# Linear attention and a ternary feed-forward layer on one core: GpSimd's wide adds in four pieces, and an output projection in fp32

## The chip, the core and the metric

The kernel runs on one core of a Trainium2 chip. The metric is the device time of one execution in microseconds. Six engines appear in the profile's rows: PE (TensorE's matmuls), PEld (its weight loads), DVE (VectorE), ACT (ScalarE), POOL (GpSimd) and SP (SyncE, which here only issues DMAs).

## What is computed

x has 8 x 1024 rows of 256 numbers in fp32. Cut to what matters:

```python
q = elu(x @ Wq.T + bq) + 1;  k = elu(x @ Wk.T + bk) + 1;  v = x @ Wv.T + bv   # 16 heads of 16
KV = einsum('bhsd,bhsm->bhmd', k, v)
Z  = 1 / (einsum('bhsd,bhd->bhs', q, k.sum(axis=2)) + 1e-6)
attn = einsum('bhsd,bhmd,bhs->bshm', q, KV, Z)
x = layernorm(x + attn @ Wo.T + bo)
h = layernorm(x) * g1 + c1
h = gelu(h @ ternary(w1).T + b1)                 # 256 -> 1024
h = layernorm(h) * g2 + c2
x = layernorm(x + h @ ternary(w2).T + b2)        # 1024 -> 256
```

`ternary` rounds a weight matrix to -1, 0 and 1 times its mean absolute value.

## The kernel before, in words

**Halves.** The 8192 rows are worked in 16 halves of 512 rows (NH = 16); a half has NT = 4 tiles of 128 rows, the 256 columns are EC = 2 chunks of 128, and the 1024 hidden columns HC = 8 chunks. Two halves make one sequence, over which the state KV is summed. Halves 0 and 1 are written out, halves 2 to 11 run in a loop of five laps of two, 12 and 13 are written out again, and 14 and 15 (`a` and `b`) have an order of their own. A half overlaps its neighbours: while PE attends half n, it projects q, k and v of half n + 2, and finishes the second feed-forward product of halves n - 1 and n - 2.

**Order.** Each engine has its own program, written by hand, and runs it strictly in order; semaphores tie the programs together. In a half, PE (lines 661 to 714) does: first chunk of q of half n + 2; `attend` of tiles 0 and 1; a `feed_2`; `attend` of tiles 2 and 3; a `project_kv`; the turning (transposing) of attn; a `project_kv` and the second chunk of q; one `turn_gelu`; `project_o`; three `turn_gelu`; two `project_kv`; the turning of z; a `feed_2`; `sum_state`; and then eight `feed_1` with two `feed_2` and four `turn_gelu` between them.

**Banks.** Matmul outputs go to eight PSUM banks. Three of them (T) rotate over attention, turned tiles, the output projection and turned GELU rows; the k-th use of T may begin when use k - 3 has been read, which `t_drained` counts. `Uses.take` numbers the uses, and each engine that does not take part in a use skips its number.

**Precision.** Products that need more than one fp32r pass split an operand into a high part in fp32r (ScalarE) and a rest (VectorE). For the output projection (`project_o`, line 559) turned attention is split into at_hi (`hi_parts`, line 795) and at_lo (`lo_parts`, line 950), and Wo into wo_hi and wo_lo during the start (lines 862 and 1202); three products are added for each chunk: at_hi x wo_hi, at_lo x wo_hi, at_hi x wo_lo. The last half keeps these parts in xt_hi and xt_lo. `attend` (line 555) and `sum_state` (line 541) multiply in fp32 already. The GELU output g is split into g_hi (line 833) and g_lo (`make_g_lo`, line 1091), an operation whose two wide inputs are both in SBUF.

**Normalisation.** `make_y1` (line 1031) adds the projection and x + bo (x_bo), takes moments, GpSimd forms the reciprocal roots (`power1`, line 430), and `make_z` (line 1054) writes z, which PE turns.

**GpSimd.** In half n it does `power1`, `power2` and `take_mean2` for half n - 1, `rows_plus_bo` for half n + 2 (bo added to four tiles of x in one operation of 128x1024, line 377), `power3` for half n - 2, `first_rows` (four row operations, line 443, then e_all added to the four tiles in one operation of 128x1024, line 448) and `make_out` for half n - 2. `x1_e_made` counts one per half.

Of the kernel before, what the change touches and what calls it, by code (L numbers as in the profile page):

```python
# [27 lines left out]
F32R = mybir.dt.float32r  # L28
ALU = mybir.AluOpType
# [35 lines left out]
def block_kernel(nc, x, x_turned, wq, wkv, wo, w1, w2, vectors, bk, bv, bo, b2, out):  # L65
# [53 lines left out]
    with ExitStack() as ctx:  # L119
        def sb(name, shape, dt=F32):  # L120
            return ctx.enter_context(nc.sbuf_tensor(name, shape, dt))

        def sem(name):
            return ctx.enter_context(nc.semaphore(name))
# [18 lines left out]
        wkv_lo = sb("wkv_lo", [P, EC, 2 * E], F32R)  # L143
        wo_hi = sb("wo_hi", [P, EC, E], F32R)
        wo_lo = sb("wo_lo", [P, EC, E], F32R)
        w1_t = sb("w1_t", [P, EC, HID], F32R)
# [88 lines left out]
        wkv_raw = attn[:].rearrange("p t e -> p (t e)").rearrange("p (c e) -> p c e", c=EC)  # L235
        wo_raw = y2[:, 0, 0:EC, :]
        bk_row = y2[0:2, 1, NT - 1, :]
# [29 lines left out]
        attn_step = sem("attn_step")  # L267
        a_hi_made = sem("a_hi_made")
        x_bo_made = sem("x_bo_made")
# [19 lines left out]
        def vcol(name, k):  # L289
            return vec[:, VEC[name][0] + k:VEC[name][0] + k + 1]  # L290
# [8 lines left out]
        def _(sp):  # L299
# [12 lines left out]
            for dst, v in ((bv_all, bv), (bo_all, bo), (b2_all, b2)):  # L312
                sp.dma_start(dst[:], v.rearrange("(a e) -> a e", a=1).to_broadcast([P, E])).then_inc(rows_loaded, 16)
            sp.dma_start(wo_raw, wo).then_inc(w_loaded[2], 16)
            load_x(Half(0))
# [38 lines left out]
        def _(pool):  # L354
# [19 lines left out]
            def rows_plus_bo(h):  # L374

                pool.wait_ge(x_loaded[h.par], 16 * (h.n // 2 + 1) + 16 * h.lap)
                pool.tensor_tensor(x_bo[:, h.par], x_bo[:, h.par], bo_all[:, None, :].to_broadcast([P, NT, E]),  # L377
                                   ALU.add).then_inc(x_bo_made, 1)

# [60 lines left out]
            def first_rows(h):  # L440

                for t in range(NT):
                    pool.tensor_scalar(x1_e[:, h.par, t], y1[:, t], r1[:, 0, t:t + 1], shift1[:, t:t + 1],
                                       ALU.mult, ALU.add).then_inc(x1_made, 1)
                if h.n == 0:
                    pool.wait_ge(consts_made, 2)
                pool.wait_ge(x1_made, h.at(NT, NT))
                pool.tensor_tensor(x1_e[:, h.par], x1_e[:, h.par], e_all[:, None, :].to_broadcast([P, NT, E]),  # L448
                                   ALU.add).then_inc(x1_e_made, 1)

            def half(h):
                power1(h)
                pool.wait_ge(r1_made, h.at(4, 4))
                if h.n >= 1:
                    power2(h.ahead(-1))
                    pool.wait_ge(x1_e_made, h.at(1, 0))
                    take_mean2(h.ahead(-1))
                if h.n < NH - 2:
                    rows_plus_bo(h.ahead(2))
                if h.n >= 2:  # L460
                    power3(h.ahead(-2))
                first_rows(h)
                if h.n >= 2:
                    make_out(h.ahead(-2))
# [10 lines left out]
            a, b = Half(NH - 2), Half(NH - 1)  # L475
            pool.wait_ge(x1_e_made, a.n)
            power2(a.ahead(-1))
# [12 lines left out]
            make_out(b.ahead(-2))  # L490
            pool.wait_ge(x1_e_made, NH)
            power2(b)
# [5 lines left out]
        def _(pe):  # L498
# [59 lines left out]

            def project_o(tu, at_hi=at_hi, at_lo=at_lo):
                for i in range(OT):  # L560
                    u, bank = tu.take()
                    pe.wait_ge(t_drained, u - 2)
                    for half_bank in range(2):
                        t, k = 2 * i + half_bank, 0
                        for ec in range(EC):
                            for a, w in ((at_hi, wo_hi), (at_lo, wo_hi), (at_hi, wo_lo)):
                                mm = pe.matmul(T[bank][:, half_bank * E:half_bank * E + E],  # L567
                                               a[:, ec, t * P:t * P + P], w[:, ec],
                                               start=(k == 0), stop=(k == 3 * EC - 1))
                                k += 1  # L570
                    mm.then_inc(t_filled, 1)
# [89 lines left out]
            def half(h):  # L661
# [24 lines left out]
                if h.n == 0:  # L686
                    pe.wait_ge(w_lo_made, 3)
                project_o(tu)
# [72 lines left out]
            for j in range(HC):  # L761
                feed_1(a, j, fu)
                if j == 0:
                    a_turned = turn_attn(tu)
                if j == 3:
                    pe.wait_ge(t_drained, a_turned)
                    project_o(tu, xt_hi, xt_lo)
                if j >= 4:
                    turn_gelu(a, 0, j - 4, tu)
# [24 lines left out]
        def _(act):  # L794
            def hi_parts(sem_made, dst, tu, scale=None):
                for c in range(EC):
                    u, bank = tu.take()
                    act.wait_ge(t_filled, u + 1)
                    act.activation(dst[:, c], T[bank][:], ACT.Identity,
                                   scale=1.0 if scale is None else vcol(scale, c)).then_inc(sem_made, 1)  # L800

# [58 lines left out]
            for c in range(EC):  # L860
                exps_q(Half(1), c, fu)
            weight_hi(2, wo_hi[:], wo_raw)
            for t in range(NT):
# [4 lines left out]
            def half(h):  # L868
# [6 lines left out]
                if near:  # L875
                    exps_q(h.ahead(2), 0, fu)
                    keys_values(h.ahead(2), 0, mu)
                hi_parts(a_hi_made, at_hi, tu)
                for t in range(OT + NT * late):
                    tu.take()  # L880
                if near:
# [3 lines left out]
                    keys_values(h.ahead(2), 3, mu)  # L885
                hi_parts(h_hi_made, ht_hi, tu, scale="g1")
                if h.n < NH - 3:
# [26 lines left out]

            skip(2 * NT)
            hi_parts(a_hi_made, at_hi, tu)
            skip(OT + 2)
            hi_parts(h_hi_made, ht_hi, tu, scale="g1")
            skip(2)
            for j in range(HC):  # L920
                make_gelu(a, j, fu)
                if j == 0:
                    hi_parts(a_hi_made, xt_hi, tu)
                if j >= 1:
                    make_g_hi(a, j - 1)
            make_g_hi(a, HC - 1)
            skip(OT + NT)
            hi_parts(h_hi_made, ht_hi, tu, scale="g1")
            for j in range(HC):
# [19 lines left out]
        def _(dve):  # L949
            def lo_parts(sem_made, made, hi, lo, tu, scale=None):  # L950

                for c in range(EC):
                    u, bank = tu.take()
                    dve.wait_ge(sem_made, made + c + 1)
                    if scale is None:
                        ins = dve.tensor_tensor(lo[:, c], T[bank][:], f32(hi[:, c]), ALU.subtract)
                    else:
                        ins = dve.scalar_tensor_tensor(lo[:, c], T[bank][:], vcol(scale, c), f32(hi[:, c]),
                                                       ALU.mult, ALU.subtract)
                    ins.then_inc(t_drained, 1)  # L960

# [238 lines left out]
            make_k(Half(1), 3, mu)  # L1200
            dve.wait_ge(w_loaded[2], 16)
            weight_lo(2, wo_raw, wo_hi[:], wo_lo[:])
            u, bank = tu.take()
# [43 lines left out]
            def half(h):  # L1247
# [6 lines left out]
                if near:  # L1254
                    make_q(h.ahead(2), 0, fu)
                    make_k(h.ahead(2), 0, mu)
                lo_parts(a_hi_made, h.at(EC), at_hi, at_lo, tu)
                if near:
# [20 lines left out]
                stats_drained = tu.first + tu.k  # L1279
                lo_parts(h_hi_made, h.at(EC), ht_hi, ht_lo, tu, scale="g1")  # L1280
                if h.n == 0:
# [38 lines left out]
            make_y2(a.ahead(-1), 0, mu)  # L1320
            lo_parts(a_hi_made, a.at(EC), at_hi, at_lo, tu)
            make_y2(a.ahead(-1), 1, mu)
# [4 lines left out]
            make_y2(a.ahead(-1), 3, mu)  # L1327
            lo_parts(h_hi_made, a.at(EC), ht_hi, ht_lo, tu, scale="g1")
            make_attn(b, tu, 2)
            y2_moments(a.ahead(-2), mu.first + mu.k)  # L1330
            for j in range(HC):
                if j == 0:
                    lo_parts(a_hi_made, b.at(EC), xt_hi, xt_lo, tu)
                if j == 2:
                    make_y1(b, tu)
                if j >= 4:
                    gelu_stats(0, j - 4, tu)
                make_g_lo(a, j)
                if j == 4:
                    make_z(b)  # L1340
            lo_parts(h_hi_made, b.at(EC), ht_hi, ht_lo, tu, scale="g1")
            for t in range(NT):
# [18 lines left out]
            dve.wait_ge(r2_made, b.at(3, 3))  # L1361
            dve.wait_ge(x1_e_made, NH)
            for t in range(NT):
# [76 lines left out]
```

## Time and profile before

| | |
|---|---|
| three runs | 673.2, 673.96, 676.23 us; median 673.96 |
| profiled execution | 673.21 us; its span 671.5 us |
| mean granted clock of TensorE | 0.98 |
| busy time | PE 610.0, DVE 559.3, ACT 386.7, POOL 364.1 us |

The span runs from the program's first instruction to its last. A share of busy time is a mean over stages with different limits. An operation's duration counts the time in which it is held up after its start. Matmul ends are modelled, so matmuls that follow each other overlap in the rows; their pace is read from start to start.

### The profile page before, as it was taken

Reading aid. Unit: us, or ns where it says so; the run is one execution under the profiler, and the core shown is the slowest. Engines: PE = TensorE matmul, PEld = TensorE weight load, DVE = VectorE, ACT = ScalarE, POOL = GpSimd, SP = SyncE. Lnnn points to the kernel's source line nnn. Section 1 sums busy time; section 2 is a strip of 40 time slices with the busy share of each in tenths; the row PEclk is TensorE's granted clock in tenths of the full one; section 3 lists DMA queues with packets and bytes.
Section 4 is the critical chain, followed back from the end, with each engine's and each line's share of the span. In section 5 each row is a group of like instructions: output and inputs, shape, how many; then the busy total and the mean of one; then the engine's idle time right before and its main releaser. Section 6 shows DMA issues by size and latency. Waiting matters only on the chain.

```text
span 671.5 us, 12005 instructions
## 1 busy us (share of the span) xinstructions
PE 610.0 (91%) x3878; PEld 529.5 (79%) x3878; DVE 559.3 (83%) x1335; ACT 386.7 (58%) x657; POOL 364.1 (54%) x461
## 2 busy tenths in 40 slices
PE   5995799899999999999999999999999999988795
PEld 4784588887888888788888878888887878977685
DVE  5875887779898789988898798987899888978887
ACT  6633757366574756657475665747466575604461
POOL 1205119067392846739283673928367391874763
PEclk9997999899999999999999999999999999989798
DMA  8300111011102011100201011020100101000002
GB/s 295 136 4 30 31 32 33 1 33 53 43 0 94 0 62 31 62 31 0 94 0 62 31 61 32 0 94 0 62 31 32 33 0 64 1 32 1 0 32 95
DMA packets 8384, 29.09 MB, mean 43 GB/s; under 512 B 1058, under 2 KB 1444, under 8 KB 8100
## 3 DMA queue, kind: packets, MB, share of 16 engines
q1 hardware_dynamic: 8208, 28.71, 12.2%
q8 instruction: 16, 0.26, 0.2%
q14 instruction: 12, 0.10, 0.0%
q10 hardware_dynamic: 148, 0.02, 0.0%
HBM read 20.33 MB, written 8.39 MB: 43 GB/s over the span
## 4 chain that ended last, share of the span: by engine, by line
PE 47%; DVE 33%; issue 13%; ACT 4%; POOL 1%; DMA 1%; DVEq 0%; ACTq 0%; SPq 0%; POOLq 0%
PE M L607 11%; DVE g_lo L1093 9%; PE F L589 7%; PE M L528 6%; PE T L504 6%; DVE st L1019 5%; PE state L541 4%; PE F L516 4%; PE T L567 3%; DVE y L1038 3%; DVE z L1059 3%; DVE st L1042 3%; PE T L555 2%; ACT g_hi L833 2%; DVE y L1070 2%
## 5 line engine op out<-in xcount | busy, mean ns | idle before, releaser
L1093 DVE SCALAR_TENSOR_TENSOR g_lo<-g,vec,g_hi 128x512 fp32r<-128x512 f32 x128 | 153.3, 1199 | 28.2 <-ACT g_hi L833 28.0
L828 ACT ACTIVATE g<-F,b_all,step 128x512 f32<-128x512 f32 x128 | 99.5, 777 | 77.4 <-PE F L589 77.0
L607 PE MATMUL M<-w_t,g_hi 128*128 128x256 f32 x496 | 126.7, 293 | 2.5 <-DVE g_lo L1093 2.5
L433 POOL TENSOR_TENSOR r<-var,minus_half 128x4 f32<-128x4 f32 x16 | 17.4, 1090 | 200.1 <-DVE var L1051 200.1
L607 PE MATMUL M<-w_t,g_lo 128*128 128x256 f32 x496 | 123.5, 284 | 0.0
L815 ACT ACTIVATE v_sb<-M 128x256 f32<-128x256 f32 x64 | 24.6, 385 | 146.2 <-PE M L530 146.2
L589 PE MATMUL F<-at_hi,w_t 128*128 128x512 f32 x256 | 107.1, 418 | 0.0
L589 PE MATMUL F<-at_lo,w_t 128*128 128x512 f32 x256 | 101.2, 395 | 0.0
L607 PEld LDWEIGHTS M<-w_t,g_hi 128*128 128x128 f32 x496 | 95.0, 192 | 4.3 <-DVE g_lo L1093 2.9
L607 PEld LDWEIGHTS M<-w_t,g_lo 128*128 128x128 f32 x496 | 95.3, 192 | 1.2
L1019 DVE BATCH_NORM_STATS2 st<-T 128x6 f32<-128x512 f32 x128 | 87.7, 688 | 6.2 <-PE T L504 6.1
L833 ACT ACTIVATE g_hi<-g,vec 128x512 fp32r<-128x512 f32 x128 | 89.7, 713 | 0.0
L504 PE MATMUL T<-ident,g 128*128 128x128 f32 x512 | 75.0, 276 | 9.5 <-DVE st L1019 8.7
L504 PEld LDWEIGHTS T<-ident,g 128*128 128x128 f32 x512 | 60.0, 141 | 27.3 <-issue 9.2
L555 PE MATMUL T<-kv,q_t 128*128 128x136 f32 x256 | 44.9, 304 | 16.6 <-DVE attn L1011 9.5
L555 PEld LDWEIGHTS T<-kv,q_t 128*128 128x128 f32 x256 | 36.3, 198 | 26.1 <-DVE attn L1011 12.1
L589 PEld LDWEIGHTS F<-at_hi,w_t 128*128 128x128 f32 x256 | 48.3, 189 | 8.1 <-ACT g L828 1.1
L589 PEld LDWEIGHTS F<-at_lo,w_t 128*128 128x128 f32 x256 | 48.5, 189 | 7.3
L528 PE MATMUL M<-wkv_hi,xt_hi 128*128 128x512 f32 x120 | 50.8, 423 | 0.7 <-DVE k_sb L973 0.7
L377 POOL TENSOR_TENSOR x_bo<-x_bo,bo_all 128x1024 f32<-128x1024 f32 x16 | 42.0, 2630 | 15.0 <-DMA x_bo<-in_x 14.9
L448 POOL TENSOR_TENSOR x_e<-x_e,e_all 128x1024 f32<-128x1024 f32 x16 | 41.7, 2604 | 13.6 <-DVE e_all L1242 12.3
L408 POOL TENSOR_TENSOR x_e<-x_e,mean_rows 128x256 f32<-128x256 f32 x60 | 48.8, 823 | 0.0
(168 smaller groups left out, 1447.9 us busy)
## 6 DMA issues: line engine op xcount, KB each, us to landing
xt_raw<-in_x_turned SPq DMA_DIRECT2D x16, 512.0 KB, 3.8
x_bo<-in_x SPq DMA_DIRECT2D x16, 512.0 KB, 3.4
out<-y SPq DMA_DIRECT2D x15, 512.0 KB, 2.9
g<-in_w SPq DMA_DIRECT2D x2, 1024.0 KB, 9.6
attn<-in_wkv SPq DMA_DIRECT2D x1, 512.0 KB, 5.7
out<-y SPq DMA_DIRECT2D x2, 256.0 KB, 2.0
y<-in_wq SPq DMA_DIRECT2D x1, 256.0 KB, 2.8
y<-in_wo SPq DMA_DIRECT2D x1, 256.0 KB, 11.6
```

Source lines behind the costliest of these rows:

```text
L377: pool.tensor_tensor(x_bo[:, h.par], x_bo[:, h.par], bo_all[:, None, :].to_broadcast([P, NT, E]), ALU.add).then_inc(x_bo_made, 1)
L408: pool.tensor_tensor(x1_e[:, h.par, t - 1], x1_e[:, h.par, t - 1], mean_rows[:, (t - 1) % 2], ALU.add).then_inc(x1_c_made, 1)
L448: pool.tensor_tensor(x1_e[:, h.par], x1_e[:, h.par], e_all[:, None, :].to_broadcast([P, NT, E]), ALU.add).then_inc(x1_e_made, 1)
L504: mm = pe.transpose(T[bank][:, at * P:at * P + P], src, ident[:])
L528: pe.matmul(M[bank][:], xt[:, ec, t * P:t * P + P], w[:, ec], start=(k == 0), stop=False)
L555: mm = pe.matmul(T[bank][:, c * AW:c * AW + AW], q_t[:, h.par, c, t * P:t * P + P], kv[:, c], start=True, stop=True)
L589: mm = pe.matmul(F[bank][:], w1_t[:, ec, j * P:j * P + P], part[:, ec], start=(k == 0), stop=(k == 2 * EC - 1))
L607: mm = pe.matmul(rows[:, 0:E], part[:, h.par, j, t * P:t * P + P], w2_t[:, j], start=(j == 0 and part is g_hi), stop=(j == HC - 1 and part ...
L828: act.activation(g[:, j], F[bank][:], ACT.Gelu, scale=step[:, 0:1], bias=b1_all[:, j:j + 1]).then_inc(gelu_made, 1)
L833: act.activation(g_hi[:, h.par, j], g[:, j], ACT.Identity, scale=vcol("g2", j)).then_inc(g_hi_made, 1)
L1019: dve.bn_stats(st2[:, t, part], T[bank][:]).then_inc(t_drained, 1)
L1093: dve.scalar_tensor_tensor(g_lo[:, h.par, j], g[:, j], vcol("g2", j), f32(g_hi[:, h.par, j]), ALU.mult, ALU.subtract).then_inc(g_lo_made, 1)
```

## The change

- `rows_plus_bo` and the add of e_all in `first_rows` issue four adds of 128x256 each in place of one of 128x1024. `x1_e_made` counts four per half, and its waits are multiplied by four.
- `project_o` multiplies fp32 attn by fp32 Wo, two products per tile (one for each chunk) in place of six.
- ScalarE copies the two banks of turned attention into attn, in place, and counts `t_drained` itself; VectorE only waits for that (`attn_taken`). The subtractions for at_lo are gone. at_hi and at_lo stay, for h.
- Wo is loaded into its own tile and is not split. PE waits for its load in half 0.
- The last half's turned attention no longer goes to xt_hi and xt_lo.

```diff
         def rows_plus_bo(h):
             pool.wait_ge(x_loaded[h.par], 16 * (h.n // 2 + 1) + 16 * h.lap)
-            pool.tensor_tensor(x_bo[:, h.par], x_bo[:, h.par], bo_all[:, None, :].to_broadcast([P, NT, E]),
-                               ALU.add).then_inc(x_bo_made, 1)
+            for t in range(NT):
+                rows = pool.tensor_tensor(x_bo[:, h.par, t], x_bo[:, h.par, t], bo_all[:], ALU.add)
+            rows.then_inc(x_bo_made, 1)
...
-                pool.tensor_tensor(x1_e[:, h.par], x1_e[:, h.par], e_all[:, None, :].to_broadcast([P, NT, E]),
-                                   ALU.add).then_inc(x1_e_made, 1)
+                for t in range(NT):
+                    pool.tensor_tensor(x1_e[:, h.par, t], x1_e[:, h.par, t], e_all[:],
+                                       ALU.add).then_inc(x1_e_made, 1)
...
-                    pool.wait_ge(x1_e_made, h.at(1, 0))
+                    pool.wait_ge(x1_e_made, h.at(NT, 0))
...
-            def project_o(tu, at_hi=at_hi, at_lo=at_lo):
+            def project_o(tu):
                 for i in range(OT):
                     u, bank = tu.take()
                     pe.wait_ge(t_drained, u - 2)
                     for half_bank in range(2):
-                        t, k = 2 * i + half_bank, 0
+                        t = 2 * i + half_bank
                         for ec in range(EC):
-                            for a, w in ((at_hi, wo_hi), (at_lo, wo_hi), (at_hi, wo_lo)):
-                                mm = pe.matmul(T[bank][:, half_bank * E:half_bank * E + E],
-                                               a[:, ec, t * P:t * P + P], w[:, ec],
-                                               start=(k == 0), stop=(k == 3 * EC - 1))
-                                k += 1
+                            mm = pe.matmul(T[bank][:, half_bank * E:half_bank * E + E],
+                                           attn[:, t, ec * P:ec * P + P], wo_sb[:, ec],
+                                           start=(ec == 0), stop=(ec == EC - 1))
                     mm.then_inc(t_filled, 1)
...
                 if h.n == 0:
-                    pe.wait_ge(w_lo_made, 3)
+                    pe.wait_ge(w_loaded[2], 16)
                 project_o(tu)
...
+            def take_attn(tu):
+                for c in range(EC):
+                    u, bank = tu.take()
+                    act.wait_ge(t_filled, u + 1)
+                    act.activation(attn[:, :, c * P:c * P + P], T[bank][:].rearrange("p (t s) -> p t s", t=NT),
+                                   ACT.Identity).then_inc(t_drained, 1)
...
-            weight_hi(2, wo_hi[:], wo_raw)
...
-                hi_parts(a_hi_made, at_hi, tu)
+                take_attn(tu)
...
+            def attn_taken(tu):
+                for c in range(EC):
+                    u, _ = tu.take()
+                dve.wait_ge(t_drained, u + 1)
...
-            weight_lo(2, wo_raw, wo_hi[:], wo_lo[:])
...
-                lo_parts(a_hi_made, h.at(EC), at_hi, at_lo, tu)
+                attn_taken(tu)
```

## Rows read from the trace of the kernel before

**Rows 1.** The page, busy us (share of the span) x instructions of each engine.

```profile
PE 610.0 (91%) x3878; PEld 529.5 (79%) x3878; DVE 559.3 (83%) x1335; ACT 386.7 (58%) x657; POOL 364.1 (54%) x461
```

**Rows 2.** Chain that ended last, start us, us, what: turnings of z, halves 2, 8, 13.

```profile
138.56 1.19 PE T L504 x8
...
334.09 1.19 PE T L504 x8
...
568.12 1.26 PE T L504 x8
```

**Rows 3.** Waits (us in total, times, longest); then PE's timeline: start us, us, [idle before].

```profile
PE T L504 <- DVE st L1019: 10.8, 12, 2.3
...
PE T L555 <- DVE attn L1011: 9.5, 13, 0.8
...
PE T L555 <- DVE st L1019: 4.3, 9, 2.0
...
358.76 0.73 PE L555 MATMUL T<-kv,q_t 128*128 128x136 f32 x4 [0.77 <-DVE attn L1011]
...
372.97 1.19 PE L504 MATMUL T<-ident,z 128*128 128x128 f32 x8 [0.42 <-DVE z L1059]
```

**Rows 4.** DVE's timeline in the same half.

```profile
346.44 2.41 DVE L1093 SCALAR_TENSOR_TENSOR g_lo<-g,vec,g_hi 128x512 fp32r<-128x512 f32 x1
...
352.85 0.97 DVE L1093 SCALAR_TENSOR_TENSOR g_lo<-g,vec,g_hi 128x512 fp32r<-128x512 f32 x1
...
354.35 2.25 DVE L1093 SCALAR_TENSOR_TENSOR g_lo<-g,vec,g_hi 128x512 fp32r<-128x512 f32 x1
...
357.80 0.24 DVE L1004 TENSOR_SCALAR den<-T 128x16 f32<-128x16 f32 x2
```

**Rows 5.** POOL's timeline: two short adds of half 2, then the same half as above.

```profile
107.41 1.45 POOL L408 TENSOR_TENSOR x_e<-x_e,mean_rows 128x256 f32<-128x256 f32 x2
...
350.69 2.59 POOL L443 TENSOR_SCALAR x_e<-y,r,shift 128x256 f32<-128x256 f32 x4
353.37 2.68 POOL L448 TENSOR_TENSOR x_e<-x_e,e_all 128x1024 f32<-128x1024 f32 x1
...
370.39 1.02 POOL L433 TENSOR_TENSOR r<-var,minus_half 128x4 f32<-128x4 f32 x1 [11.09 <-DVE var L1051]
```

**Rows 6.** g_lo: the page's group (busy us, mean ns); the line's view (ns min/median/max).

```profile
L1093 DVE SCALAR_TENSOR_TENSOR g_lo<-g,vec,g_hi 128x512 fp32r<-128x512 f32 x128 | 153.3, 1199 | 28.2 <-ACT g_hi L833 28.0
...
L1093 DVE SCALAR_TENSOR_TENSOR g_lo<-g,vec,g_hi x128: 726/872/3009, 68.4 to 654.1; 128x512 fp32r<-128x512 f32 x128
```

**Rows 7.** Two fp32 records (timeline), their stretch's clock (last but two), twelve projection products (chain).

```profile
67.42 0.37 PE L658 MATMUL T<-ce_rows,pick 2*128 2x256 f32 x1
...
67.64 0.37 PE L658 MATMUL T<-ce_rows,pick 2*128 2x256 f32 x1
...
67.00:68.00 1.00, 1.00 (x5) 0.61 (x5) 0.00 (x0) 1.00 (x2) 0.00 (x0) 1.00 0.00 0
...
365.22 1.45 PE T L567 x12
```

**Rows 8.** Timelines of ACT (g_hi, at_hi) and DVE (y1, second part), same half.

```profile
352.31 1.33 ACT L833 ACTIVATE g_hi<-g,vec 128x512 fp32r<-128x512 f32 x2
...
362.14 1.07 ACT L799 ACTIVATE at_hi<-T 128x512 fp32r<-128x512 f32 x2
...
368.13 0.69 DVE L1038 TENSOR_TENSOR y<-T,x_bo 128x512 f32<-128x512 f32 x1
```

**Rows 9.** DVE's timeline: held-up operations of halves 0, 1 and 13.

```profile
55.50 2.47 DVE L1228 TENSOR_SCALAR pick<-ones,ident 2x128 f32<-2x128 f32 x2
...
72.12 2.99 DVE L1093 SCALAR_TENSOR_TENSOR g_lo<-g,vec,g_hi 128x512 fp32r<-128x512 f32 x1
...
116.44 2.81 DVE L1093 SCALAR_TENSOR_TENSOR g_lo<-g,vec,g_hi 128x512 fp32r<-128x512 f32 x1
...
587.62 2.88 DVE L1093 SCALAR_TENSOR_TENSOR g_lo<-g,vec,g_hi 128x512 fp32r<-128x512 f32 x1
```

More of the change, by code:

```diff
@@ L143, in block_kernel @@
         wkv_lo = sb("wkv_lo", [P, EC, 2 * E], F32R)
-        wo_hi = sb("wo_hi", [P, EC, E], F32R)
-        wo_lo = sb("wo_lo", [P, EC, E], F32R)
+        wo_sb = sb("wo_sb", [P, EC, E])
         w1_t = sb("w1_t", [P, EC, HID], F32R)
@@ L235, in block_kernel @@
         wkv_raw = attn[:].rearrange("p t e -> p (t e)").rearrange("p (c e) -> p c e", c=EC)
-        wo_raw = y2[:, 0, 0:EC, :]
         bk_row = y2[0:2, 1, NT - 1, :]
@@ L267, in block_kernel @@
         attn_step = sem("attn_step")
-        a_hi_made = sem("a_hi_made")
         x_bo_made = sem("x_bo_made")
@@ L313, in _ @@
                 sp.dma_start(dst[:], v.rearrange("(a e) -> a e", a=1).to_broadcast([P, E])).then_inc(rows_loaded, 16)
-            sp.dma_start(wo_raw, wo).then_inc(w_loaded[2], 16)
+            sp.dma_start(wo_sb[:], wo).then_inc(w_loaded[2], 16)
             load_x(Half(0))
@@ L475, in _ @@
             a, b = Half(NH - 2), Half(NH - 1)
-            pool.wait_ge(x1_e_made, a.n)
+            pool.wait_ge(x1_e_made, NT * a.n)
             power2(a.ahead(-1))
@@ L490, in _ @@
             make_out(b.ahead(-2))
-            pool.wait_ge(x1_e_made, NH)
+            pool.wait_ge(x1_e_made, NT * NH)
             power2(b)
@@ L766, in _ @@
                     pe.wait_ge(t_drained, a_turned)
-                    project_o(tu, xt_hi, xt_lo)
+                    project_o(tu)
                 if j >= 4:
@@ L794, in _ @@
         def _(act):
-            def hi_parts(sem_made, dst, tu, scale=None):
+            def take_attn(tu):
                 for c in range(EC):
@@ L798, in hi_parts @@
                     act.wait_ge(t_filled, u + 1)
-                    act.activation(dst[:, c], T[bank][:], ACT.Identity,
-                                   scale=1.0 if scale is None else vcol(scale, c)).then_inc(sem_made, 1)
+                    act.activation(attn[:, :, c * P:c * P + P], T[bank][:].rearrange("p (t s) -> p t s", t=NT),
+                                   ACT.Identity).then_inc(t_drained, 1)
+            def hi_parts(dst, tu):
+                for c in range(EC):
+                    u, bank = tu.take()
+                    act.wait_ge(t_filled, u + 1)
+                    act.activation(dst[:, c], T[bank][:], ACT.Identity, scale=vcol("g1", c)).then_inc(h_hi_made, 1)
             def exps_q(h, c, fu):
@@ L885, in half @@
                     keys_values(h.ahead(2), 3, mu)
-                hi_parts(h_hi_made, ht_hi, tu, scale="g1")
+                hi_parts(ht_hi, tu)
                 if h.n < NH - 3:
@@ L915, in _ @@
             skip(2 * NT)
-            hi_parts(a_hi_made, at_hi, tu)
+            take_attn(tu)
             skip(OT + 2)
-            hi_parts(h_hi_made, ht_hi, tu, scale="g1")
+            hi_parts(ht_hi, tu)
             skip(2)
@@ L922, in _ @@
                 if j == 0:
-                    hi_parts(a_hi_made, xt_hi, tu)
+                    take_attn(tu)
                 if j >= 1:
@@ L927, in _ @@
             skip(OT + NT)
-            hi_parts(h_hi_made, ht_hi, tu, scale="g1")
+            hi_parts(ht_hi, tu)
             for j in range(HC):
@@ L949, in _, with lo_parts @@
         def _(dve):
-            def lo_parts(sem_made, made, hi, lo, tu, scale=None):
+            def attn_taken(tu):
+                for c in range(EC):
+                    u, _ = tu.take()
+                dve.wait_ge(t_drained, u + 1)
+            def lo_parts(h, tu):
                 for c in range(EC):
                     u, bank = tu.take()
[L954 to L960, printed above, removed]
+                    dve.wait_ge(h_hi_made, h.at(EC, c + 1))
+                    dve.scalar_tensor_tensor(ht_lo[:, c], T[bank][:], vcol("g1", c), f32(ht_hi[:, c]),
+                                             ALU.mult, ALU.subtract).then_inc(t_drained, 1)
             def make_q(h, c, fu):
@@ L1200, in _ @@
             make_k(Half(1), 3, mu)
-            dve.wait_ge(w_loaded[2], 16)
-            weight_lo(2, wo_raw, wo_hi[:], wo_lo[:])
             u, bank = tu.take()
@@ L1279, in half @@
                 stats_drained = tu.first + tu.k
-                lo_parts(h_hi_made, h.at(EC), ht_hi, ht_lo, tu, scale="g1")
+                lo_parts(h, tu)
                 if h.n == 0:
@@ L1320, in _ @@
             make_y2(a.ahead(-1), 0, mu)
-            lo_parts(a_hi_made, a.at(EC), at_hi, at_lo, tu)
+            attn_taken(tu)
             make_y2(a.ahead(-1), 1, mu)
@@ L1327, in _ @@
             make_y2(a.ahead(-1), 3, mu)
-            lo_parts(h_hi_made, a.at(EC), ht_hi, ht_lo, tu, scale="g1")
+            lo_parts(a, tu)
             make_attn(b, tu, 2)
@@ L1332, in _ @@
                 if j == 0:
-                    lo_parts(a_hi_made, b.at(EC), xt_hi, xt_lo, tu)
+                    attn_taken(tu)
                 if j == 2:
@@ L1340, in _ @@
                     make_z(b)
-            lo_parts(h_hi_made, b.at(EC), ht_hi, ht_lo, tu, scale="g1")
+            lo_parts(b, tu)
             for t in range(NT):
@@ L1361, in _ @@
             dve.wait_ge(r2_made, b.at(3, 3))
-            dve.wait_ge(x1_e_made, NH)
+            dve.wait_ge(x1_e_made, NT * NH)
             for t in range(NT):
```

## The prediction

> **What bounds the kernel now.** I read the busy shares first. PE is the fullest engine, 610.0 of 671.5 us, with DVE behind it and POOL at about half [rows 1]. PE's share counts modelled, overlapping ends, so the next view is time itself. From the turning of z in half 2 to that in half 13 lie 568.12 - 138.56 = 429.56 us, that is 39.05 a half; the half from 334.09 to 372.97 took 38.88 [rows 2, 3].
>
> Then what PE waits for in a half. The view of waits puts 10.8, 9.5 and 4.3 us of the run on DVE, for banks of T that it has not yet read (statistics of the turned GELU, attention), and the timeline shows the largest one: the second pair of attend starts at 358.76 after 0.77 us of idle time [rows 3]. These waits stand together, from the last turned GELU of a half to the attention of the next. The three sums hold 34 waits; idle time is counted from a modelled end about 0.28 behind the point at which the next matmul could have followed, so 24.6 us becomes about 34 us at most, near 2 us a half. The wait for z (0.42 shown [rows 3]) is of another kind and stays, as below.
>
> Why DVE is late is in its own timeline. A g_lo takes 0.73 us at best and 0.87 in the median, yet 3.01 at most and 1.20 in the mean [rows 6]. In this half one took 2.41 us at 346.44 and one 2.25 at 354.35 [rows 4]. The second began in the middle of POOL's wide x1_e add, which ran from 353.37 to 356.05, and ended at 356.60, so it did its work only when the add had ended; the first stands in the same way to the x_bo add. Under POOL's four row operations of 350.69 to 353.28 the g_lo of 352.85 took only 0.97 [rows 4, 5]. So a g_lo waits for one POOL instruction, not for a series, and the length of that instruction is the price. 28 of the 128 g_lo are of the long kind, 2.2 to 3.0 us each.
>
> **The change part by part.** *The split adds.* Each of the 28 goes from about 2.5 to what a g_lo takes under short POOL work, 0.97: 28 x 1.5 = 43 us, 2.6 a half, off DVE. (From the total: 128 x (1.199 - 0.872) = 42 us [rows 6].) More g_lo will now meet a short add. Ends for that: nothing each, or a whole short add of 0.7 us (two follow each other in 1.45, the second 0.75 long [rows 5]). I take 0.25, the excess of the 0.97 one, which is the nearest row; for four g_lo a half that eats 1.0 of the 3.2 us that the two long ones of this half lose.
> On POOL a wide add of 2.68 becomes four of about 0.70, 2.8 us; where DVE's g_lo come between, up to 0.74 more for each. That is 0.3 to 6 us a half, and POOL then waits 11.09 us for DVE's variance [rows 5], so it costs nothing; without this cover x1_e and the stored rows would come late. Waits for x1_e_made count four to a half instead of one and are met as before. Loads and stores keep their number and place: SP's queue is passed by nothing.
>
> *How much of it PE gets.* DVE cannot run ahead of ACT: the last g_hi ends at 353.64 [rows 8]. Following DVE's order from 346.4 with g_lo at 0.75 to 1.0 puts the first step of attention (den, now 357.80 [rows 4]) at 356.0 here and about 2.5 earlier in the other parity. PE then finds nearly all banks free: I take 1.8 of its 2 us a half. Ends: 0.4, if four g_lo each wait a whole short add, and 2.0.
>
> *The output projection.* 24 fp32r products per half go, 12 in 1.45 us [rows 7], 2.90 in all. In their place stand 8 fp32 products of 256 columns, and each fp32 product shows as two records (the two of attend's x4 in rows 3). The nearest row is the fp32 product with the same 256 columns: its records follow each other in 67.64 - 67.42 = 0.216 us, at a granted clock of 1.00, which is 2.4 GHz [rows 7]. 16 x 0.216 = 3.46 us, so **+0.56 us a half**, on the path: y1 starts its second part at 368.13, right when the products of that part are through [rows 8]. The chain from there over the moments and r1 to z moves by the same 0.5, so PE's wait for z stays.
>
> *Turned attention.* ACT's copy of two banks (1.07 us, ending 363.21 [rows 8]) stays and writes attn instead of at_hi; in four strips of 128 columns it could cost 0 to 0.2 more. DVE's two subtractions go. PE's project_o, which comes some 1.8 us after ACT's end (365.22 is the start of its second half [rows 7]), waited for neither. DVE now waits for ACT's copies before make_k; behind that wait stand the next make_k, one set of statistics and y1. make_k needs an exponential that ACT makes after the copies, so nobody comes later. Gain and cost: nothing.
> At the start, the split of wo falls away on ACT and DVE, ahead of waits for other things: nothing.
>
> **The sum**, against the profiled execution (673.21; its span is 671.5).
> - To the first turning of z: +0.5 (projection).
> - Half 1 up to its z: g_lo of 72.12 (2.99) gives 2.2, pick of 55.50 (2.47, two tiny operations under an x_bo add) 1.3 [rows 9]: -3.5 + 0.56 = -2.9.
> - Half 2: g_lo of 116.44 (2.81 [rows 9]) and its twin, 2.8 reach PE: -2.2.
> - Eleven halves: 11 x (-1.8 + 0.56) = -13.6.
> - The end: g_lo of 587.62 (2.88 [rows 9]) and its twin give 1.8 (ACT and four sets of statistics limit them), one more under the last x1_e add 1.3, two projections +1.1: -2.0.
>
> Together -20.2: 653.0. The median of the runs shown is 0.75 above the profiled one, so the forecast is **653.5 us**.
>
> **Rivals.** *Half the gain.* DVE's g_lo and POOL's short adds take turns: POOL's series is stretched by DVE and then meets four or more g_lo, each waiting half to all of a short add. Then DVE recovers about 1 us a half instead of 1.8: 11 x (-1.0 + 0.56) = -4.8, half of the rest, -3.5: **665 us**. For it: 0.97 is not 0.73. Against it: between two g_lo DVE works on PSUM tiles that no POOL work delays, which gives POOL its turn. The Trainium skill, SBUF — State Buffer, section Who interferes with whom, states that VectorE and GpSimd share a port pair that whoever starts first holds for the whole instruction while the other blocks, also with two SBUF inputs on VectorE. By that rule the holding works in both directions, which is this rival; the trace agrees on VectorE's side (2.25 us ended 0.55 after POOL's add), and on POOL's side it is seen only in part.
>
> *Nothing left over.* A different wait takes the place of DVE's (ACT's exponentials, the GELU, POOL's x1_e rows), so that PE gets 0.5 a half and pays 0.56: **674 us**. Against it: ACT is idle most of the stretch behind its last g_hi.
>
> *Slower.* POOL's four adds stand ready in its queue and the port stays with POOL until the fourth is done. DVE is then held 2.8 us instead of 2.4 to 2.7, twice a half, up to 0.8 us more on the way to attend, and the projection adds 0.56: 14 x 1.3 plus 2 = **+20, 693 us**. It decides as soon as a g_lo that meets a split add lasts over 2.5 us; at about 2.1 gain and cost balance. Against it: the 0.97 under four operations in a row [rows 4, 5].
>
> That the change does not do what it says would show at once: POOL must have 96 more instructions, and fp32 records must stand where fp32r ones did.
>
> **How the numbers follow.** The forecast case has 0.66, half the gain 0.20, nothing left over 0.08, slower 0.06. The lower end takes every DVE wait of PE as gone (11 x -1.44 = -15.8, and -9 outside): 646 at the median, and 1 us for the rest: 645. The upper end holds the half-gain case with its spread: 668. Differences under 0.5% (3.4 us) a measurement of this kernel can hardly tell from no change. Faster: the first two cases, 0.86; same: most of the third, 0.07; slower: 0.07.
>
> **What would show it.** Right: no g_lo near 2.3 us, its mean below 1.0; the idle time ahead of attend's second pair near nothing; z turned every 37.8 us; project_o's 16 records 0.216 us apart; POOL's idle time before r1 still several us; DVE's busy time down by some 60 us (43, and 32 subtractions). Wrong: g_lo that still end with the last add of a series; attend still waiting for DVE though g_lo is short; or fp32 records closer together than 0.216.

## The result, and the profile after

The changed kernel takes 656.06 us (median of 4 runs, 655.12 to 657.91) beside 675.1 us for the kernel before (4 runs): a ratio of 0.9723, interval 0.9688 to 0.9759, so it is faster by 2.4 to 3.1%. The profiled execution took 657.91 us (span 656.2, mean granted clock 0.986), at the upper end of those four. One of the six runs of the second experiment's kernel ran at a granted clock of 0.558 and took 1010.56 us; the numbers below leave it out.

First the page: busy us of the engines, and the groups that the change touches.

```profile
PE 611.0 (93%) x3750; PEld 529.2 (81%) x3750; DVE 510.5 (78%) x1302; ACT 386.0 (59%) x656; POOL 388.3 (59%) x557
...
L1098 DVE SCALAR_TENSOR_TENSOR g_lo<-g,vec,g_hi 128x512 fp32r<-128x512 f32 x128 | 119.9, 938 | 32.1 <-ACT g_hi L837 31.6
...
L375 POOL TENSOR_TENSOR x_bo<-x_bo,bo_all 128x256 f32<-128x256 f32 x64 | 73.0, 1172 | 16.5 <-DMA x_bo<-in_x 16.4
...
L447 POOL TENSOR_TENSOR x_e<-x_e,e_all 128x256 f32<-128x256 f32 x64 | 53.0, 858 | 12.1 <-DVE e_all L1245 10.8
```

POOL has 96 more instructions, and DVE lost 48.8 us of busy time [rows 1]. 33.4 of them are g_lo's: its mean fell from 1.199 to 0.938 us [rows 6]. The other side of it stands on POOL: an add of 128x256, 0.7 us when two follow each other undisturbed [rows 5], takes 1.17 and 0.86 us in the mean.

The line's own view (shortest, median and longest in ns) shows which g_lo changed: the long ones are gone, the median stayed.

```profile
L1098 DVE SCALAR_TENSOR_TENSOR g_lo<-g,vec,g_hi x128: 726/880/1334, 70.2 to 638.8; 128x512 fp32r<-128x512 f32 x128
```

Then the time itself, PE's timeline at the turnings of z of halves 0, 1, 2, 7, 8 and 13 (a turning is x8; where the row says fewer, the others stand in a row apart).

```profile
56.91 1.09 PE L503 MATMUL T<-ident,z 128*128 128x128 f32 x8 [2.54 <-DVE z L1064]
...
98.72 1.04 PE L503 MATMUL T<-ident,z 128*128 128x128 f32 x6 [0.35 <-DVE z L1064]
...
137.57 1.19 PE L503 MATMUL T<-ident,z 128*128 128x128 f32 x8 [0.42 <-DVE z L1064]
...
327.62 1.08 PE L503 MATMUL T<-ident,z 128*128 128x128 f32 x7 [0.42 <-DVE z L1064]
...
365.01 1.19 PE L503 MATMUL T<-ident,z 128*128 128x128 f32 x8 [0.42 <-DVE z L1064]
...
554.39 1.05 PE L503 MATMUL T<-ident,z 128*128 128x128 f32 x6 [0.34 <-DVE z L1064]
```

From half 2 to half 13 it is (554.39 - 137.57) / 11 = 37.89 us a half, beside 39.05 [rows 2] (the turning at 334.09 there is that of half 7, not 8). The half shown ahead of the prediction takes 365.01 - 327.62 = 37.39, and its neighbours 38.43: the two kinds of half now differ by 1.0 us, where it was 0.4 (38.88 and 39.26). The wait for z is the same 0.42 as before [rows 3].

The waits in total, their number and the longest (us), and one row of the chain that ended last:

```profile
DVE k_sb L978 <- ACT exp_k L825: 43.1, 31, 2.0
...
PE T L503 <- DVE st L1024: 5.4, 6, 1.4
...
PE T L554 <- DVE attn L1016: 4.0, 8, 0.8
...
ACT xt_hi L847 <- DMA xt_raw<-in_x_turned: 3.0, 2, 2.7
```

```profile
356.67 3.47 PE T L565 x16
```

The two largest of the waits that the prediction named, for statistics and for attention, fell from 10.8 and 9.5 us [rows 3] to 5.4 and 4.0. The projection is 16 records in 3.47 us, 0.217 apart, where 24 took 2.90 [rows 7]. DVE waits 43.1 us in all for ACT's exponentials; in the trace of before the same wait is 24.0.

Last, the stretch that the prediction argued from, on DVE and on POOL:

```profile
347.00 0.81 DVE L1098 SCALAR_TENSOR_TENSOR g_lo<-g,vec,g_hi 128x512 fp32r<-128x512 f32 x1
...
348.35 0.97 DVE L1098 SCALAR_TENSOR_TENSOR g_lo<-g,vec,g_hi 128x512 fp32r<-128x512 f32 x1
349.24 0.24 DVE L1009 TENSOR_SCALAR den<-T 128x16 f32<-128x16 f32 x2
```

```profile
338.98 5.17 POOL L375 TENSOR_TENSOR x_bo<-x_bo,bo_all 128x256 f32<-128x256 f32 x4
...
348.86 3.12 POOL L447 TENSOR_TENSOR x_e<-x_e,e_all 128x256 f32<-128x256 f32 x4
```

The last two g_lo end before den without a long one (2.25 us before [rows 4]), and den starts 15.77 us ahead of z's turning, where it was 372.97 - 357.80 = 15.17 [rows 3, 4]. The price went to POOL: four x_bo adds fill 5.17 us where one took 2.85. POOL still stands idle for 8.1 us ahead of r1 in this half (11.09 before [rows 5]), so the longer series costs nothing there.

### The profile page after: what moved, and what is told of

Read it like the earlier page. It is cut to its first block, busy times and chain, and to the rows that moved or that the text cites. A ratio compares the mean times of both kernels' runs of the same rounds, so it can differ in the third digit from the quotient of the medians.

```text
span 656.2 us, 11815 instructions
## 1 busy us (share of the span) xinstructions
PE 611.0 (93%) x3750; PEld 529.2 (81%) x3750; DVE 510.5 (78%) x1302; ACT 386.0 (59%) x656; POOL 388.3 (59%) x557
## 4 chain that ended last, share of the span: by engine, by line
PE 59%; DVE 24%; issue 6%; POOL 5%; DMA 3%; ACT 2%; DVEq 0%; ACTq 0%; SPq 0%; POOLq 0%
PE M L604 13%; PE F L586 11%; PE T L565 8%; PE T L503 7%; PE M L527 6%; DVE g_lo L1098 5%; PE F L515 4%; PE state L540 4%; DVE st L1024 4%; PE T L554 4%; DMA xt_raw<-in_x_turned 3%; DVE z L1064 3%; DVE xt_lo L1120 2%; DVE y L1043 2%; DVE q_t L971 2%
## 5 line engine op out<-in xcount | busy, mean ns | idle before, releaser
L1098 DVE SCALAR_TENSOR_TENSOR g_lo<-g,vec,g_hi 128x512 fp32r<-128x512 f32 x128 | 119.9, 938 | 32.1 <-ACT g_hi L837 31.6
L375 POOL TENSOR_TENSOR x_bo<-x_bo,bo_all 128x256 f32<-128x256 f32 x64 | 73.0, 1172 | 16.5 <-DMA x_bo<-in_x 16.4
L447 POOL TENSOR_TENSOR x_e<-x_e,e_all 128x256 f32<-128x256 f32 x64 | 53.0, 858 | 12.1 <-DVE e_all L1245 10.8
L978 DVE TENSOR_TENSOR k_sb<-exp_k,M 128x256 f32<-128x256 f32 x64 | 26.4, 413 | 43.1 <-ACT exp_k L825 43.1
L565 PE MATMUL T<-wo_sb,attn 128*128 128x256 f32 x256 | 57.9, 379 | 0.0
L565 PEld LDWEIGHTS T<-wo_sb,attn 128*128 128x128 f32 x256 | 47.5, 190 | 6.0
```

The source lines that it names most:

```text
L375: rows = pool.tensor_tensor(x_bo[:, h.par, t], x_bo[:, h.par, t], bo_all[:], ALU.add)
L447: pool.tensor_tensor(x1_e[:, h.par, t], x1_e[:, h.par, t], e_all[:], ALU.add).then_inc(x1_e_made, 1)
L978: dve.tensor_tensor(k_sb[:, t], exp_k[:, t % 2], M[bank][:, 0:E], ALU.max).then_inc(m_drained, 1)
L1098: dve.scalar_tensor_tensor(g_lo[:, h.par, j], g[:, j], vcol("g2", j), f32(g_hi[:, h.par, j]), ALU.mult, ALU.subtract).then_inc(g_lo_made, 1)
```

## The experiments

Each kernel was run beside the kernel before on the same chip, whose medians there were 673.5 to 673.8 us. "Period" is the mean time from one z turning to the next over halves 2 to 13. Ratios are to the kernel before.

**1. The split alone**, with the projection of before:

```diff
 # the kernel before
-                pool.tensor_tensor(x_bo[:, h.par], ...)
+                for t in range(NT): rows = pool.tensor_tensor(x_bo[:, h.par, t], ...)
...
-                pool.tensor_tensor(x1_e[:, h.par], ...)
+                for t in range(NT): pool.tensor_tensor(x1_e[:, h.par, t], ...)
```

> The kernel before with GpSimd's two wide adds in four pieces and nothing else; the projection stays in three fp32r products. Theory (the whole gain comes from g_lo no longer waiting for a wide add, and the fp32 projection costs 0.56 us a half): the changed kernel less 16 x 0.56, about 647 us, 0.96 of before. Mean g_lo near 0.94 us, z turned every 37.3 us. Rival (the gain comes from the 32 subtractions that VectorE no longer does, 20 us of busy time): little of the gain shows here, 665 us or more.

Measured: 648.58 us, ratio 0.9618 (0.958 to 0.9656), period 37.31; g_lo 0.936 us in the mean. The theory holds; the whole gain, and more, is the split's.

**2. The fp32 projection alone**, both adds wide:

```diff
 # the changed kernel
-                for t in range(NT): rows = pool.tensor_tensor(x_bo[:, h.par, t], ...)
+                pool.tensor_tensor(x_bo[:, h.par], ...)
...
-                for t in range(NT): pool.tensor_tensor(x1_e[:, h.par, t], ...)
+                pool.tensor_tensor(x1_e[:, h.par], ...)
```

> The changed kernel with both adds wide again: only the projection in fp32 and the copy in place of the split. Theory: 16 x 0.56 slower than before, about 683 us, 1.013 of before; g_lo mean as before, 1.20 us; z turned every 39.6 us. Rival (VectorE's freed 1.29 us a half reaches PE): faster than before, about 660 to 668 us.

Measured: 683.1 us, ratio 1.0138 (1.0105 to 1.0171), period 39.63: slower than before, as the theory had it. Its line of g_lo, with the long ones of before:

```profile
L1096 DVE SCALAR_TENSOR_TENSOR g_lo<-g,vec,g_hi x128: 725/856/2995, 69.6 to 664.3; 128x512 fp32r<-128x512 f32 x128
```

From both runs: the split takes 1.74 us off a half (39.05 - 37.31), and the projection adds 0.58 whether the adds are wide (39.63 - 39.05) or short (37.89 - 37.31). The two parts add up. The subtractions that DVE no longer makes (its busy time is 537.5 here, 21.8 less than before) gave PE nothing: DVE's wait for the exponentials is 43.7 us in this kernel too, as in the changed one, so much of the time that they left is spent waiting for ACT.

**3. The length of one add**: two pieces of 128x512 in place of four.

```diff
 # the changed kernel
-                for t in range(NT): rows = pool.tensor_tensor(x_bo[:, h.par, t], ...)
+                for t in range(0, NT, 2): rows = pool.tensor_tensor(x_bo[:, h.par, t:t + 2], ...)
 # and the same for x1_e, counting 2
```

> The changed kernel with each wide add in two pieces of 128x512 instead of four. Theory (a g_lo waits for the rest of the one GpSimd add that it meets, so the longest wait goes with the length of a piece): longest g_lo about 0.73 + 1.3 = 2.0 us, mean 1.0 to 1.05, time between the changed kernel and before, 659 to 665 us. Rival (what counts is that GpSimd's work can be interrupted at all, not the length of a piece): as the changed kernel, 654 to 658 us.

Measured: 666.32 us, ratio 0.988 (0.9853 to 0.9908), period 38.60, just above the span expected. The longest g_lo is now 1.9 us, 1.17 longer than a free one; an add of 128x512 takes 1.27 us at best:

```profile
L1099 DVE SCALAR_TENSOR_TENSOR g_lo<-g,vec,g_hi x128: 726/965/1897, 72.1 to 648.6; 128x512 fp32r<-128x512 f32 x128
```

**4. Eight pieces** of 128x128:

```diff
 # the changed kernel
-                for t in range(NT): rows = pool.tensor_tensor(x_bo[:, h.par, t], ...)
+                for t in range(NT):
+                    for c in range(EC): rows = pool.tensor_tensor(x_bo[:, h.par, t, c * P:c * P + P], ...)
 # and the same for x1_e
```

> The changed kernel with each wide add in eight pieces of 128x128. Theory (the wait goes with the length of a piece; PE still waits 0.3 and 0.6 us in every second half): longest g_lo about 1.1 us, mean 0.85 to 0.9, 651 to 655 us. Rival (GpSimd's fixed cost per piece makes the series longer, so that more g_lo meet it): 656 to 662 us.

Measured: 649.26 us, ratio 0.9628 (0.9608 to 0.9647), period 37.36: better than expected. With 1, 2, 4 and 8 pieces the time is 683.1, 666.32, 656.06 and 649.26 us, and the longest g_lo 2.995, 1.897, 1.334 and 1.232 us. From four pieces to eight the longest hardly moves; there the mean of g_lo falls from 0.938 to 0.886 us, and that of xt_lo, another operation of two wide inputs in SBUF, from 1.72 to 1.45. The time follows the length of one add, not the sum of the adds, which grows (POOL is busy for 364.0, 372.0, 388.3 and 407.0 us).

**5. Moving instead of cutting.** The x_bo add stays wide and stands behind make_out; x_e in four.

```diff
 # the changed kernel, one x_bo add of 128x1024
-                if h.n < NH - 2: rows_plus_bo(h.ahead(2))
                 if h.n >= 2: power3(h.ahead(-2))
                 first_rows(h)
                 if h.n >= 2: make_out(h.ahead(-2))
+                if h.n < NH - 2: rows_plus_bo(h.ahead(2))
```

> The changed kernel with the add of bo wide again, but issued at the end of GpSimd's half, behind the stored rows, where VectorE has no operation with two inputs in SBUF; the add of e_all stays in four. Theory (only a meeting costs, not the width): no g_lo meets the add of bo, g_lo mean about 0.85 us, time at or a little below the changed kernel, 651 to 656 us; GpSimd's idle time before r1 shrinks by nothing, as the work is the same. Rival (a wide add holds VectorE wherever it stands, or the later x_bo is waited for by y1): 660 us or more.

Measured: 659.4 us, ratio 0.9784 (0.9755 to 0.9812): between what the theory and the rival gave. The period is 37.68, better than the changed kernel's 37.89, but half 1 took 45.55 us (41.81) and half 2 40.13 (38.85). In halves 0 and 1 there is no make_out to stand behind, so the wide add still starts with a g_lo. POOL, and then DVE, in half 0:

```profile
76.41 2.40 POOL L374 TENSOR_TENSOR x_bo<-x_bo,bo_all 128x1024 f32<-128x1024 f32 x1
```

```profile
76.40 2.97 DVE L1097 SCALAR_TENSOR_TENSOR g_lo<-g,vec,g_hi 128x512 fp32r<-128x512 f32 x1
```

That start had been overlooked. The kernel with fp32r projection, both adds in four, and the move from half 2 on only:

```diff
 # the kernel of the first experiment
-                if h.n < NH - 2: rows_plus_bo(h.ahead(2))
+                if h.n < 2: rows_plus_bo(h.ahead(2))
...
                 if h.n >= 2:
                     make_out(h.ahead(-2))
+                    if h.n < NH - 2: rows_plus_bo(h.ahead(2))
```

> The kernel before with both adds in four, the projection in three fp32r products, and from half 2 on the add of bo issued behind the stored rows instead of ahead of power3 (halves 0 and 1 keep its place). Theory (meetings alone cost; where the add stood behind the stored rows a half took 37.64 us instead of 37.89): the split alone, 648.6 us, less 11 x 0.25 = about 646 us. Rival (the g_lo that no longer meet the add of bo meet the earlier add of e_all instead): 648 us or more.

Measured: 644.82 us, ratio 0.9571 (0.9552 to 0.959), period 37.10: as the theory had it.

**6. Which of the two adds?** One cut in four, the other left wide, by undoing one part of the change's diff each time (first x1_e wide, then x_bo wide).

```diff
 # first kernel: the changed kernel with
-                for t in range(NT): pool.tensor_tensor(x1_e[:, h.par, t], ...)
+                pool.tensor_tensor(x1_e[:, h.par], ...)
 # second kernel: the changed kernel with
-                for t in range(NT): rows = pool.tensor_tensor(x_bo[:, h.par, t], ...)
+                pool.tensor_tensor(x_bo[:, h.par], ...)
```

> The changed kernel with the add of e_all wide again; only the add of bo is in four. With both adds wide this kernel took 683 us, with both in four 656. Theory (VectorE runs without a gap from the first held-up g_lo to the attention, so each delay reaches PE whole, less what slack is left): each add has about half of the 27 us, 665 to 674 us here. Rival (VectorE catches up between the two, only the later add counts): 680 us or more here.

Measured: 677.6 us (ten runs, 673.59 to 680.39), ratio 1.0044 (1.0021 to 1.0067).

> The changed kernel with the add of bo wide again in its old place; only the add of e_all is in four. Theory: 664 to 673 us, and the gains of this run and of the one that splits only the add of bo come to 20 to 30 us together. Rival (only the later add counts): 656 to 659 us.

Measured: 673.32 us, ratio 0.9986 (0.9967 to 1.0005).

Against 683.1 with both wide, cutting one gives 5.5 or 9.8 us, together 15.3; cutting both gives 27.0. Neither theory nor rival foresaw that. With x1_e wide, most halves alternate between 41.6 and 37.3 us (two of the long ones take 40.0). In a half of 41.6, PE's timeline, then POOL's and DVE's, then windows whose last column but two is the granted clock:

```profile
318.89 0.94 PE L553 MATMUL T<-kv,q_t 128*128 128x136 f32 x4 [2.04 <-DVE attn L1015]
319.47 0.79 PE L526 MATMUL M<-wkv_hi,xt_hi 128*128 128x512 f32 x1
320.06 0.63 PE L526 MATMUL M<-wkv_hi,xt_lo 128*128 128x512 f32 x1
320.48 0.63 PE L526 MATMUL M<-wkv_lo,xt_hi 128*128 128x512 f32 x1
```

```profile
315.08 2.38 POOL L446 TENSOR_TENSOR x_e<-x_e,e_all 128x1024 f32<-128x1024 f32 x1
```

```profile
315.10 2.90 DVE L1097 SCALAR_TENSOR_TENSOR g_lo<-g,vec,g_hi 128x512 fp32r<-128x512 f32 x1
```

```profile
317.00:319.00 2.00, 0.11 (x1) 0.11 (x2) 2.00 (x7) 0.00 (x0) 2.00 (x4) 1.00 0.00 0
319.00:321.00 2.00, 2.00 (x8) 1.71 (x9) 1.76 (x9) 0.00 (x0) 1.19 (x3) 0.57 0.00 0
321.00:323.00 2.00, 2.00 (x10) 1.71 (x9) 0.67 (x2) 0.36 (x2) 0.00 (x0) 0.58 0.92 303
323.00:325.00 2.00, 2.00 (x14) 1.75 (x13) 0.42 (x1) 1.78 (x5) 0.00 (x0) 1.00 0.55 221
```

The last g_lo ahead of attention starts 0.02 us after the add and takes all of it. PE then stands idle for 2.04 us, and in the 4 us behind that the granted clock is 0.57 and 0.58, near the lower of its two levels (1.2 of 2.4 GHz): the products follow each other every 0.43 us instead of 0.235, and from the first project_kv to the second it is 3.87 us (319.47 to 323.34) instead of 2.40 in the other half. So the stall and the slower products behind it make up 3.5 of the 4.3 us between the two halves. In the other half g_lo is out of the way, and the half is as short as with both adds cut. With x_bo wide, the halves are all alike (39.4 and 39.1) with waits of PE of at most 0.8 us in two of them (295 to 373 us), and a longest g_lo of 3.0 us. What one cut is worth depends on which operations then meet; why the meetings fall as they do was not followed further.

**7. All together**: the projection of before with the adds in eight; the same with the move of the fifth experiment; and in sixteen pieces of 128x64.

```diff
 # the kernel of the first experiment
-                for t in range(NT): rows = pool.tensor_tensor(x_bo[:, h.par, t], ...)
+                for t in range(NT):
+                    for c in range(EC): rows = pool.tensor_tensor(x_bo[:, h.par, t, c * P:c * P + P], ...)
 # and the same for x1_e; second kernel: x_bo behind make_out from half 2 on;
 # third kernel, without the move: four pieces of 64 columns in place of two of 128
```

> The kernel before with both adds in eight pieces of 128x128 and the projection in fp32r as before. Theory (the cost of the fp32 projection does not depend on the pieces; it was 7.5 us between the two kernels with four pieces, 656.06 - 648.58, which is 0.47 a half): 649.3 - 7.5 = 641.8 us, 639 to 644; z every 36.8 to 37.0 us; g_lo about 0.89 us in the mean. Rival (with PE no longer waiting for DVE, the shorter projection only lengthens the wait for z, since DVE or ACT now sets the pace): 646 to 649 us, and the waits for z or for g_hi grow by about 0.5 a half.

Measured: 639.05 us, ratio 0.9498 (0.9463 to 0.9532), period 36.74: at the low end of the theory's span. The waits for z are 9.8 us in all and those of g_lo for g_hi 31.7; with eight pieces and fp32 they are 9.8 and 32.3. They did not grow, so the rival falls.

> As the run with eight pieces and fp32r, and from half 2 on the x_bo adds stand behind make_out. If moving and cutting relieve the same g_lo, the move adds nothing: within 1.5 us of the kernel without the move. If what is left of g_lo over 0.87 us still reaches PE, the move gives 1.5 to 4 us, as it did with four pieces (648.58 to 644.82).

Measured: 637.65 us, ratio 0.947 (0.9437 to 0.9504), the fastest of the study, 18.4 us below the changed kernel. The move adds 1.4 us, inside the span of the first theory and inside the spread of both. Yet the periods differ: eight pieces alone go between 36.6 and 36.9, and with the move every half from 3 to 12 takes 36.6.

> The kernel before with both adds in sixteen pieces of 128x64. Theory (the price is the piece's length; between four and eight pieces g_lo fell from 0.94 to 0.89 in the mean, and the floor without any add is near 0.87): within 2 us of eight pieces, g_lo mean 0.86 to 0.89, and POOL busy at least 10 us above it for the issue of 1024 more adds. Rival (the issue of short adds costs POOL so much that x1_e comes late): at least 5 us slower than eight pieces, with PE or DVE waiting for x_e or z.

Measured: 643.89 us, ratio 0.9552 (0.9505 to 0.9599). That is 4.8 us slower than eight pieces, between what the theory and the rival gave. Steady halves take the same 36.6, so the shorter pieces cost nothing there, although POOL makes 256 adds more than with eight and is busy for 447.0 us instead of 407.5. The loss stands at the ends. The first turning of z comes 2.6 us later (56.41 against 53.83), and 1.6 of that is a stretch from 34 to 38 us in which TensorE's granted clock is 0.62 and 0.53 where it is 1.00 with eight pieces; the changed kernel's trace has the same stretch (below), so it need not belong to the pieces. The other loss is 4.0 in half 14 (45.25 instead of 41.24), where x_e comes late, as the rival had it:

```profile
DVE y L1078 <- POOL x_e L412: 14.3, 8, 5.4
...
PE M L615 <- DVE y L1078: 4.4, 1, 4.4
```

## Where the prediction held, and where it did not

The forecast was 653.5 us in a range of 645 to 668. Measured against the profiled execution of before, its sum was -20.2 and came out at -15.3 (657.91 - 673.21). By its own steps:

- **Eleven halves: -13.6 predicted, -12.7 measured** (11 x 37.89 against 429.56). The projection was sized at 0.56 and cost 0.58. The split was sized at 1.8 and gave 1.74. It had been taken as all but 0.2 of PE's waits. The kernel without them all runs at 36.6, so DVE really cost PE 39.05 - 36.6 = 2.4 a half, not "near 2", and 0.7 was left over. That 1.8 and 1.74 lie so close is in part luck: more was to be had than the prediction took, and more was left over. With the projection that floor is 37.2: the half shown (37.4) is near it, its neighbours (38.43) are 1.2 above. In these attend still waits for DVE though g_lo is short, a sign that the prediction itself had named as speaking against it; "near nothing" was wrong there. In the half before the one shown, DVE, POOL and PE:

```profile
310.67 1.27 DVE L1098 SCALAR_TENSOR_TENSOR g_lo<-g,vec,g_hi 128x512 fp32r<-128x512 f32 x1
```

```profile
310.65 3.25 POOL L447 TENSOR_TENSOR x_e<-x_e,e_all 128x256 f32<-128x256 f32 x4
```

```profile
312.83 0.73 PE L554 MATMUL T<-kv,q_t 128*128 128x136 f32 x4 [0.41 <-DVE attn L1016]
```

  The last g_lo ahead of attention meets the series and is held for 0.54 us (1.27 beside 0.73), not for the 0.25 that the prediction took for each; and all of it falls on the way to attend.
- **Half 1: -2.9 predicted, -1.2 measured.** The step that failed is "g_lo of 72.12 gives 2.2": it counted one held-up operation and let the series of short adds pass free. In the trace of before, 72.12 + 2.99 is followed by two that are little disturbed; after, the four adds of 4.70 us meet three wide operations. DVE in the trace of before, then DVE and POOL in that of after:

```profile
75.04 1.21 DVE L1115 TENSOR_TENSOR xt_lo<-xt_raw,xt_hi 128x1024 fp32r<-128x1024 f32 x1
76.17 0.74 DVE L1093 SCALAR_TENSOR_TENSOR g_lo<-g,vec,g_hi 128x512 fp32r<-128x512 f32 x1
```

```profile
73.87 1.33 DVE L1098 SCALAR_TENSOR_TENSOR g_lo<-g,vec,g_hi 128x512 fp32r<-128x512 f32 x1
75.13 1.76 DVE L1120 TENSOR_TENSOR xt_lo<-xt_raw,xt_hi 128x1024 fp32r<-128x1024 f32 x1
76.81 1.22 DVE L1098 SCALAR_TENSOR_TENSOR g_lo<-g,vec,g_hi 128x512 fp32r<-128x512 f32 x1
```

```profile
73.92 4.70 POOL L447 TENSOR_TENSOR x_e<-x_e,e_all 128x256 f32<-128x256 f32 x4 [10.84 <-DVE e_all L1245]
```

  From the start of the first of the three to the end of the last it was 4.79 us and is 4.16: 0.6 gained, not 2.2. The other term of this half held: the two pick operations take 1.29 us instead of 2.47, 1.2 gained of 1.3. This is the rival of half the gain at work in one place: both engines take turns, and each is held by the other. The Trainium skill, SBUF — State Buffer, section Who interferes with whom, states an exclusive hold of the shared ports; the trace agrees in both directions, 1.76 for xt_lo on one side and 4.70 for four adds on the other.
- **Half 2: -2.2 predicted, -2.7 measured**; **the end: -2.0 and -1.6.**
- **The first turning of z: +0.5 predicted, +2.8 measured** (56.91 against 54.07 in the trace of before). PE's timeline at the sum_state ahead of it, first before, then after, and a window of after with its granted clock (last column but two):

```profile
33.71 2.03 PE L541 MATMUL state<-v_sb,k_sb 128*128 128x129 f32 x16
35.50 0.47 PE L516 MATMUL F<-xt_hi,wq_hi 128*128 128x512 f32 x1
```

```profile
34.41 3.62 PE L540 MATMUL state<-v_sb,k_sb 128*128 128x129 f32 x16
37.78 0.48 PE L515 MATMUL F<-xt_hi,wq_hi 128*128 128x512 f32 x1
```

```profile
34.00:36.00 2.00, 2.00 (x12) 2.00 (x12) 0.51 (x3) 0.00 (x0) 0.00 (x0) 0.57 0.00 0
```

  PE comes to sum_state 0.7 us later than before, behind a wait of ACT of 2.7 us for a transfer of x_turned that landed late. Then 1.6 us go to TensorE's clock: from 34 to 38 us 0.57 is granted, near the lower of its two levels, where it was 1.00 before, so that sum_state takes 3.37 us from start to start instead of 1.79. The rest, some 0.5, is the projection, as predicted. What delayed the transfer and what lowered the clock there stay open: PE had stood idle for 1.62 us some 7 us earlier, but with sixteen pieces the same stretch is slow behind waits of 0.3 us only. Kernels with the fp32 projection turn z first between 54.4 and 56.6 in their profiles. The three other executions of the changed kernel have a mean granted clock of 0.989 instead of 0.986, some 2 us over the span, so this start may well be why the profiled one lies 1.85 above the median; no trace of them shows it.
- **Turned attention and the split of Wo: nothing predicted.** The second experiment shows it for the subtractions. The copy into attn still takes 1.07 us for both banks. DVE's wait for ACT grew instead, as far as the time saved went.
- **DVE's busy time: some -60 predicted, -48.8 measured.** g_lo fell by 33.4 us and the subtractions by 21.8; the rest grew by some 6, since xt_lo meets short adds now: its 15 operations fill 25.8 us, 19.3 before. The prediction had no term for it.

The rival on the slower side fell: no g_lo lasted over 1.34 us. That g_lo waits for one POOL instruction and not for a series, on which the forecast rested, is what the row of piece lengths (1, 2, 4, 8) shows.

Two slips of the prediction change nothing in this. The terms of its lower end add up to 673.96 - 24.8 = 649.2 us and not to 646, so that end would be 648. And the row at 365.22 [rows 7] shows the first half of project_o's products, not the second: they begin at 364.98, and the last starts at 367.81. The 1.8 us that the prediction counts from ACT's end is right.

## What to carry to other kernels

Where two engines hold each other up for whole instructions, cut the instructions of the one that has time to spare: the length of one piece sets the other's delay, until the added time makes the engine late (here between 8 and 16 pieces). Count every wide operation that a series will meet, not the one that was worst before, and look at the halves at the start and at the end, whose order differs. A part that costs time can hide in a change that is faster as a whole: here the fp32 projection lost 7.5 us (656.06 against 648.58) that the split had won.

## What was not expected of the hardware

- The short x_bo adds on POOL took 1.17 us in the mean, beside 0.73 at best, and a series of four 5.17 where one wide add took 2.85: the hold acts on GpSimd too, not on VectorE alone.
- After an idle stretch of 2.04 us ahead of attend, TensorE's granted clock stood at 0.57 and 0.58 in the 4 us behind it, which cost 1.5 us more. Around the wait of 0.42 ahead of z's turning at 365.01 in the changed kernel it is 1.00 throughout (356 to 370 us). In that kernel's first half the same low clock cost 1.6 us without an idle stretch right ahead of it.
- An add starting 0.02 us ahead of a g_lo is enough for the whole loss (2.90 us instead of 0.73): halves of 41.6 and of 37.3 us alternate in one kernel. The recorded order of two such starts does not tell who is held: in the fifth experiment g_lo starts at 76.40 and the add at 76.41, and it is g_lo that takes 2.97 us, the add 2.40.
